# Tables split into one piece a unit, with all raw tables in memory at once, and 64-sample products behind the last Gram

## The chip, the core and the metric

The kernel runs on one core of one Trainium2 chip. It is one program for five engines, each with its own queue of instructions: TensorE (PE) multiplies matrices and transposes, VectorE (DVE) and ScalarE (ACT) copy and rectify, GpSimd (POOL) issues the gathers of table rows, and SyncE (SP) issues the other transfers. The engines are synchronised by semaphores that are written out by hand; nothing reorders an engine's instructions. The metric is the time of one execution on the device in microseconds; of several executions the median is given.

## The reference

For each of 2048 samples, 32 rows of 256 numbers are looked up, one from each of 32 tables; the dot products of all pairs of rows, with 16 dense features, go through three layers:

```python
e = jnp.stack([tbl_0[ids[:, 0]], ..., tbl_31[ids[:, 31]]], axis=1)   # 2048 x 32 x 256
z = dots[:, iu, ju]            # dots = einsum('bnd,bmd->bnm', e, e), pairs i < j: 496 numbers
h = jnp.concatenate([z, dense_ctx], axis=1)                          # 512 numbers
h = jnp.maximum(h @ W_top1 + b_top1, 0.0)                            # 512
h = jnp.maximum(h @ W_top2 + b_top2, 0.0)                            # 256
y = h @ W_top3                                                       # 1
```

## The kernel before

**Blocks, units, tiles.** The samples are worked through in 32 blocks of 64 (the code's `t`); two blocks are a tile (`n`, 16 of them). A unit (`u`) is four fields of a block: two gathers by GpSimd (line 229, 128 rows of 1 KB each), four transposes on TensorE into `ps_turn` (line 242), one copy by ScalarE into `cols` (line 450). Blocks 0 to 3 have eight units, the others seven; the text writes (t,u). There are 228 units and 456 gathers. Gathers write one of eight buffers `rows`; a gather for unit x waits until unit x - 8 has been transposed (line 223). In the last block the units are cut so that each holds one half of the samples and eight fields.

**Picks.** From block 4 on, four small tables (1000 rows) are not gathered. Their rows are picked by TensorE: a one-hot matrix, which VectorE makes from ids that ScalarE spreads (lines 467, 570), is multiplied with the table, in two halves (`pick`, lines 271 and 273). Each table stands in memory as a high part and a low part of lower precision, so that the products keep the table's precision. The high part is a copy by ScalarE (`make_hi`, line 460). The low part is table minus high part, by two matmuls for each of four pieces of 512 columns (`split_table`, lines 257 and 259) and a copy by VectorE (line 635). The raw tables of 1 MB lie in memory that is used for other things later: two in `cols`, one in `stage`, and the fourth again in `stage`, loaded once the first three are split. `split_table` runs for a whole table at a time: tables 0 to 2 in (1,4) to (1,6), table 3 in (3,6), pieces alternating between two PSUM banks.

**Grams and layers.** While block t is transposed, TensorE makes the pair products (Gram) of block t - 1 in two to four parts, each between two units (line 293), and VectorE regroups them into `pairs` (line 583). When two blocks are there, the first layer of the tile (line 326, weights `w1_sb`, 2 MB) runs in an odd block at unit 1, and the second (line 340) and third (line 348) in the next block at units 0 and 4. ScalarE rectifies after the first (line 488), VectorE after the second (line 594) and copies the score (line 602). All three use the bank `ps_l1`.

**The tail.** The last tile's first layer is done in three pieces of samples: 64 samples (block 30), and 32 and 32 (the halves of block 31). Each piece's products with all 512 columns are accumulated in strips (`partial_layer1`, line 364), copied by VectorE (line 621), and the strips are summed by a matmul that also transposes (`sum_layer1`, line 373). The order on TensorE:

```python
                        if u == 4:
                            half_gram(0)
                            partial_layer1(0)      # 64 samples
...
            partial_layer1(1)
            half_gram(1)
            sum_layer1(0)
            sum_layer1(1)
            partial_layer1(2)
            sum_layer1(2)
            last_layer2()
```

## Time and profile before

| | |
|---|---|
| time, median of 3 runs (lowest, highest) | 601.79 us (601.14, 603.83) |
| profiled execution: its own time, its span | 603.46 us, 601.7 us |
| busy: TensorE, its weight loads | 524.6 us (87%), 460.3 us (77%) |
| busy: GpSimd, VectorE, ScalarE | 432.1 us (72%), 278.4 us (46%), 216.8 us (36%) |
| mean granted TensorE clock | 0.989 of full |
| chain that ended last | TensorE 70%, GpSimd 11%, transfers 10%, issue 7% |
| moved | 72.10 MB, of it 59.80 MB by the gathers |

The span goes from the first to the last instruction; the execution's own time is some 1.8 us longer, for what lies around it. A matmul's row in the profile begins when its operands are read, and it overlaps the next, so the distance between the starts of two rows says more than the sum of their lengths. GpSimd's row of a gather is the making of its descriptors; the rows of the table land later. The share of an engine is a mean over the whole span: what happens at one place is read from the timeline there.

### The profile page before, as it was taken

To read this page: it belongs to the slowest core of one execution; us is meant where nothing else is said; L and a number is where in the kernel's file an instruction comes from. 1 tells how busy PE (TensorE), PEld (TensorE's weight loads), DVE (VectorE), ACT (ScalarE), POOL (GpSimd) and SP (SyncE) were. 2 spreads that over 40 slices of the span, in tenths; PEclk is the share of its full clock that TensorE was granted. 3 is DMA by queue.
4 is the path that set the end of the run, shared out by engine and by line. 5 is a ranking of instruction groups with operands and counts; after the bars stand their busy time and mean duration, and the time that the engine had idled before them with its cause. 6 is when DMAs were issued, how large, how long until landed. Compare 5 with 4: busy or idle time off the path is not lost.

```text
span 601.7 us, 24854 instructions
## 1 busy us (share of the span) xinstructions
PE 524.6 (87%) x11402; PEld 460.3 (77%) x11402; DVE 278.4 (46%) x606; ACT 216.8 (36%) x423; POOL 432.1 (72%) x463
## 2 busy tenths in 40 slices
PE   1458998998989999999979889898988989898897
PEld 0234795897979798888969778797978879797765
DVE  3002752744555564726345552445555254434253
ACT  1223233333343443343323434233343433333552
POOL 6776577777777777777777777777777777777740
PEclk9999997999999999999999999899999999999998
DMA  5588453343434343343434343343434333333320
GB/s 146 191 233 230 124 149 108 109 121 109 123 110 124 111 122 112 111 122 108 125 110 124 110 119 113 108 124 110 124 108 122 110 107 107 109 107 110 106 74 1
DMA packets 26411, 72.10 MB, mean 120 GB/s; under 512 B 8426, under 2 KB 9338, under 8 KB 25680
## 3 DMA queue, kind: packets, MB, share of 16 engines
q0 software_dynamic: 21888, 59.80, 35.2%
q1 hardware_dynamic: 4420, 10.72, 5.7%
q8 instruction: 90, 1.47, 1.0%
q14 instruction: 13, 0.11, 0.1%
HBM read 70.48 MB, written 0.01 MB: 117 GB/s over the span
## 4 chain that ended last, share of the span: by engine, by line
PE 70%; POOL 11%; DMA 10%; issue 7%; DVE 1%; ACT 1%; SPq 0%; ACTq 0%
PE ps_l L326 18%; PE ps_turn L242 16%; PE ps_gram L293 12%; POOL rows L229 11%; DMA rows<-in_table,index 10%; PE ps_pick L271 7%; PE ps_pick L273 7%; PE ps_l L340 2%; PE ps_l L257 2%; PE ps_pick L257 1%; PE ps_l L348 1%; PE ps_l L364 1%; PE ps_pick L382 1%; PE ps_gram L310 0%; DVE pairs L583 0%
## 5 line engine op out<-in xcount | busy, mean ns | idle before, releaser
L229 POOL DMA_INDIRECT rows<-in_table,index x456 | 431.3, 946 | 147.2 <-issue 119.4
L450 ACT COPY cols<-ps_turn 128x512 f32<-128x512 f32 x221 | 128.4, 590 | 321.7 <-PE ps_turn L242 321.3
L583 DVE COPY pairs<-ps_gram 32x112 f32<-32x112 f32 (+1 forms) x484 | 181.5, 375 | 131.8 <-PE ps_gram L293 125.6
L242 PE MATMUL ps_turn<-identity,rows 128*128 128x128 f32 x912 | 147.7, 291 | 49.9 <-DMA rows<-in_table,index 49.4
L242 PEld LDWEIGHTS ps_turn<-identity,rows 128*128 128x128 f32 x912 | 102.7, 145 | 68.6 <-DMA rows<-in_table,index 46.9
L293 PE MATMUL ps_gram<-cols 128*32 128x32 f32 x7936 | 108.8, 201 | 20.3 <-issue 18.0
L293 PEld LDWEIGHTS ps_gram<-cols 128*32 128x32 f32 x7936 | 89.9, 111 | 46.0 <-issue 40.2
L570 DVE TENSOR_TENSOR one_hot<-ps_wide,row_number 125x2048 fp32r<-125x2048 f32 x28 | 63.9, 2282 | 115.9 <-ACT ps_wide L467 115.9
L271 PE MATMUL ps_pick<-one_hot,table_hi 125*128 125x256 f32 x448 | 115.2, 295 | 0.4 <-ACT stage L471 0.4
L326 PE MATMUL ps_l<-pairs,w_sb 128*128 128x128 f32 x960 | 109.9, 275 | 1.4 <-DVE score L602 1.4
L273 PE MATMUL ps_pick<-one_hot,table_lo 125*128 125x256 f32 x448 | 110.6, 284 | 0.0
L326 PEld LDWEIGHTS ps_l<-pairs,w_sb 128*128 128x128 f32 x960 | 108.5, 192 | 1.7 <-DVE pairs L583 1.7
L271 PEld LDWEIGHTS ps_pick<-one_hot,table_hi 125*128 125x128 f32 x448 | 86.0, 192 | 0.6 <-issue 0.6
L273 PEld LDWEIGHTS ps_pick<-one_hot,table_lo 125*128 125x128 f32 x448 | 86.2, 192 | 0.0
L471 ACT COPY stage<-ps_pick 128x512 f32<-128x512 f32 x28 | 30.6, 1092 | 37.2 <-PE ps_pick L273 37.2
L635 DVE CAST table_lo<-ps_l 125x512 fp32r<-125x512 f32 x8 | 5.5, 692 | 52.0 <-PE ps_l L259 52.0
L340 PE MATMUL ps_l<-hidden,w_sb 128*128 128x128 f32 x224 | 27.4, 275 | 0.0
L340 PEld LDWEIGHTS ps_l<-hidden,w_sb 128*128 128x128 f32 x224 | 26.1, 192 | 0.2 <-issue 0.2
L478 ACT COPY cols<-stage 128x512 f32<-128x512 f32 x28 | 17.5, 624 | 0.2
L488 ACT ACTIVATE hidden<-ps_l,b_sb 128x128 f32<-128x128 f32 x60 | 17.2, 377 | 0.0
L467 ACT CAST ps_wide<-pick_id 125x256 f32<-125x256 int32 x28 | 10.7, 383 | 5.5 <-DMA pick_id<-in_pick_ids 5.5
L594 DVE TENSOR_SCALAR hidden<-ps_l,b_sb 128x128 f32<-128x128 f32 x28 | 8.5, 347 | 0.5
(72 smaller groups left out, 138.8 us busy)
## 6 DMA issues: line engine op xcount, KB each, us to landing
rows<-in_table,index POOLq DMA_INDIRECT x456
pick_id<-in_pick_ids SPq DMA_DIRECT2D x14, 250.0 KB
w_sb<-in_w_t SPq DMA_DIRECT2D x1, 2048.0 KB, 23.5
cols<-in_tbl SPq DMA_DIRECT2D x2, 1000.0 KB
stage<-in_tbl SPq DMA_DIRECT2D x2, 1000.0 KB
w_sb<-in_W_top SPq DMA_DIRECT2D x1, 512.0 KB, 26.8
pairs<-in_dense_t SPq DMA_DIRECT2D x16, 8.0 KB
scores<-score SPq DMA_DIRECT2D x16, 0.5 KB
```

The source lines that it names most:

```text
L229: pool.indirect_dma_start(out=rows[x % ROWS][:, k, :], out_offset=None, in_=table, in_offset=bass.IndirectOffsetOnAxis(ap=index[:, t, i:i ...
L242: last = pe.transpose(ps_turn[x % TURNS][:, h, SPG * k:SPG * (k + 1), :], rows[x % ROWS][:, k, h * P:(h + 1) * P], identity[:, :])
L257: pe.matmul(ps_low[x % 2], identity[0:VP, 0:VP], raw_v[:, 512 * i:512 * (i + 1)], start=True, stop=False)
L271: pe.matmul(ps_pick[:, h, :], table_hi[:, j, c, h * P:(h + 1) * P], one_hot[q % 2][:, c, :], start=(c == 0), stop=False)
L273: last = pe.matmul(ps_pick[:, h, :], table_lo[:, j, c, h * P:(h + 1) * P], one_hot[q % 2][:, c, :], start=False, stop=(c == VC - 1))
L293: last = pe.matmul(ps_gram[b % 2][N_FIELDS * j:N_FIELDS * (j + 1), g, :], x, x, start=(h == 0), stop=(h == HALVES - 1))
L326: last = pe.matmul(ps_l1[:, m, :], w1_sb[:, c, m * P:(m + 1) * P], pairs[n % 2][:, c, :], start=(c == 0), stop=(c == KC - 1))
L340: last = pe.matmul(ps_late_l2[m] if n == TILES - 2 else ps_l1[:, m, :], w2_sb[:, c, m * P:(m + 1) * P], hidden1[:, c, :], start=(c == 0), ...
L450: act.copy(cols[t % COLS][:, :, :, FPU * u:FPU * (u + 1)], ps_turn[x % TURNS][:, :, :, :]).then_inc(cols_ready, 1)
L471: act.copy(stage[q // PICKS % 2][:, :, :, q % PICKS], ps_pick[:, :, :]).then_inc(stage_ready, 1)
L570: dve.tensor_tensor(one_hot[q % 2][:, :, :], ps_ids[0:VP, :].unsqueeze(1).broadcast_to([VP, VC, GROUP]), row_number[:, :].unsqueeze(2).bro ...
L583: last = dve.tensor_copy(pairs[n % 2][N_FIELDS * q:N_FIELDS * (q + 1), c0:KC, per * j + s0:per * j + s0 + FQ] .rearrange("p c g -> p g c") ...
```

## The change

The low part of a table is made in pieces, one piece behind the transposes of a unit: table 0 in (1,4) to (1,7), table 1 in (2,0) to (2,3), tables 2 and 3 in (3,0) to (3,7). All pieces use one PSUM bank, `ps_l1`, and ScalarE copies them out in place of VectorE. The four raw tables have places of their own, two in `stage` and two in `w1_sb`; so the weights of the first layer are loaded when the last piece is done, and the first layer of tile 0 moves from (3,1) to (4,6), its second and third layer to (5,1) and (5,3), and the first layer of tile 1 from (5,1) to (5,4). From block 6 on the order is as it was, up to block 30. There and in block 31 the Gram of the block before is made in one part at unit 0. In the tail, the products of 64 samples come behind the last half of the last Gram, and the three pieces change their order to 32, 64, 32.

```diff
+    def piece(t, u):
+        if t == 1 and u >= 4:
+            return u - 4
+        if t == 2 and u < 4:
+            return PIECES + u
+        if t == 3:
+            return 2 * PIECES + u
+        return -1
+
     def gram_parts(t):
         if t >= BLOCKS - 2:
-            return {0: (0, FQ // 2), 1: (FQ // 2, FQ)}
+            return {0: (0, FQ)}
...
-                     [cols[COLS - 1][:, h, :, :].rearrange("p s f -> p (s f)") for h in range(HALVES)] +
-                     [stage[1][:, :, :, :].rearrange("p h s j -> p (h s j)")] * 2]
+                     [stage[g][0:VP, :, :, :].rearrange("p h s j -> p (h s j)") for g in range(2)] +
+                     [w1_flat[:, 0:VC * D], w1_flat[:, VC * D:2 * VC * D]]]
...
-            sp.wait_ge(table_loaded[0], 16)
-            load_table(2)
-            sp.wait_ge(table_loaded[1], 16)
-            sp.dma_start(w1_sb[:, :, :], w1_t).then_inc(w1_loaded, 16)
+            for j in range(2):
+                sp.wait_ge(table_loaded[j], 16)
+                load_table(j + 2)
...
-            sp.wait_ge(low_done, 3 * PIECES)
-            load_table(3)
+            sp.wait_ge(ids_spread, 2)
+            load_ids(2)
+            sp.wait_ge(low_done, PICKS * PIECES)
+            sp.dma_start(w1_sb[:, :, :], w1_t).then_inc(w1_loaded, 16)
...
-            def split_table(j):
...
+            def split_piece(x):
+                j, i = x // PIECES, x % PIECES
+                if i == 0:
+                    pe.wait_ge(hi_ready, j + 1)
+                if x >= 1:
+                    pe.wait_ge(lo_ready, x)
...
-                    if t == 1 and u in (4, 5, 6):
-                        split_table(u - 4)
-                    if t == 3 and u == 6:
-                        split_table(3)
+                    if piece(t, u) >= 0:
+                        split_piece(piece(t, u))
...
-                    if 3 <= t < BLOCKS - 1 and t % 2 == 1 and u == 1:
+                    if t == BPG and u == UNITS - 1:
+                        layer1(0)
+                    if t == BPG + 1:
+                        if u == 1:
+                            layer2(0)
+                        if u == 3:
+                            layer3(0)
+                        if u == 4:
+                            layer1(1)
+                    if BPG + 2 < t < BLOCKS - 1 and t % 2 == 1 and u == 1:
                         layer1((t - 3) // 2)
...
                         if u == 4:
                             half_gram(0)
-                            partial_layer1(0)
                         if u == 5:
                             layer3(TILES - 2)
+            partial_layer1(0)
+            half_gram(1)
             partial_layer1(1)
-            half_gram(1)
             sum_layer1(0)
+            partial_layer1(2)
             sum_layer1(1)
-            partial_layer1(2)
             sum_layer1(2)
...
+            def take_lo(x):
+                j, i = x // PIECES, x % PIECES
+                act.wait_ge(low_done, x + 1)
+                act.copy(table_lo[:, j, :, :].rearrange("p c d -> p (c d)")[:, 512 * i:512 * (i + 1)], ps_low
+                         ).then_inc(lo_ready, 1)
...
                     evacuate(t, u)
+                    if piece(t, u) >= 0:
+                        take_lo(piece(t, u))
+                    if t == BPG and u == UNITS - 1:
+                        relu1(0)
+                    if t == BPG + 1 and u == UNITS - 1:
+                        relu1(1)
...
                 if t % 2 == 1 and t < JOBS:
                     make_one_hot(t)
-                if t == 3:
-                    take_lo(3)
-                if t % 2 == 0 and 4 <= t < BLOCKS:
+                if t == BPG + 1:
+                    relu2(0)
+                    take_score(0)
+                if t % 2 == 0 and BPG < t < BLOCKS:
                     relu2((t - 4) // 2)
                 regroup(t - 1)
...
```

The high parts are made by ScalarE before the copies of (1,3), (1,7), (2,6) and (3,2). The line numbers of the changed kernel differ by some 10: 253 for the transposes, 265 and 266 for a piece, 300 and 317 for Grams, 334, 347 and 355 for the three layers, 372 and 381 for products and sums of the tail.

TensorE's order in block 1, from the transposes of (1,4) on, before (the whole of table 0, then a part of the Gram and the next unit):

```order
L242 MATMUL ps_turn<-identity,rows 128x128 x4
L257 MATMUL ps_l<-cols,identity 125x512
L259 MATMUL ps_l<-table_hi,minus_identity 125x512
L257 MATMUL ps_pick<-cols,identity 125x512
L259 MATMUL ps_pick<-table_hi,minus_identity 125x512
L257 MATMUL ps_l<-cols,identity 125x512
L259 MATMUL ps_l<-table_hi,minus_identity 125x512
L257 MATMUL ps_pick<-cols,identity 125x512
L259 MATMUL ps_pick<-table_hi,minus_identity 125x512
L293 MATMUL ps_gram<-cols 32x32 x32
L242 MATMUL ps_turn<-identity,rows 128x128 x4
```

and the same place now, units (1,4) to (1,6):

```order
L253 MATMUL ps_turn<-identity,rows 128x128 x4
L265 MATMUL ps_l<-stage,identity 125x512
L266 MATMUL ps_l<-table_hi,minus_identity 125x512
L300 MATMUL ps_gram<-cols 32x32 x32
L253 MATMUL ps_turn<-identity,rows 128x128 x4
L265 MATMUL ps_l<-stage,identity 125x512
L266 MATMUL ps_l<-table_hi,minus_identity 125x512
L300 MATMUL ps_gram<-cols 32x32 x32
L253 MATMUL ps_turn<-identity,rows 128x128 x4
L265 MATMUL ps_l<-stage,identity 125x512
L266 MATMUL ps_l<-table_hi,minus_identity 125x512
```

Three of four pieces have moved behind later transposes. TensorE's order in block 5, from (5,1) to the end of the block and the second layer of tile 1, before:

```order
L242 MATMUL ps_turn<-identity,rows 128x128 x4
L326 MATMUL ps_l<-pairs,w_sb 128x128 x32
L242 MATMUL ps_turn<-identity,rows 128x128 x4
L293 MATMUL ps_gram<-cols 32x32 x32
L242 MATMUL ps_turn<-identity,rows 128x128 x4
L293 MATMUL ps_gram<-cols 32x32 x32
L242 MATMUL ps_turn<-identity,rows 128x128 x4
L293 MATMUL ps_gram<-cols 32x32 x32
L242 MATMUL ps_turn<-identity,rows 128x128 x4
L293 MATMUL ps_gram<-cols 32x32 x32
L242 MATMUL ps_turn<-identity,rows 128x128 x8
L340 MATMUL ps_l<-hidden,w_sb 128x128 x8
```

and now, from (5,1) to (5,5):

```order
L253 MATMUL ps_turn<-identity,rows 128x128 x4
L347 MATMUL ps_l<-hidden,w_sb 128x128 x8
L253 MATMUL ps_turn<-identity,rows 128x128 x4
L300 MATMUL ps_gram<-cols 32x32 x32
L253 MATMUL ps_turn<-identity,rows 128x128 x4
L355 MATMUL ps_l<-hidden,w_sb 1x128 x2
L300 MATMUL ps_gram<-cols 32x32 x32
L253 MATMUL ps_turn<-identity,rows 128x128 x4
L334 MATMUL ps_l<-pairs,w_sb 128x128 x32
L300 MATMUL ps_gram<-cols 32x32 x32
L253 MATMUL ps_turn<-identity,rows 128x128 x4
L300 MATMUL ps_gram<-cols 32x32 x32
```

The second and third layer of tile 0 stand in block 5 now, and the first layer of tile 1 has gone from (5,1) to (5,4). TensorE's order in the tail, from the first half of the last Gram on, before:

```order
L310 MATMUL ps_gram<-cols 32x32 x64
L364 MATMUL ps_l<-w_sb,pairs 64x512 x8
L242 MATMUL ps_turn<-identity,rows 128x128 x4
L348 MATMUL ps_pick<-hidden,w_sb 1x128 x2
L242 MATMUL ps_turn<-identity,rows 128x128 x4
L364 MATMUL ps_wide<-w_sb,pairs 32x512 x8
L310 MATMUL ps_gram<-cols 32x32 x64
L373 MATMUL ps_l<-fold,stage 128x64 x4
L373 MATMUL ps_gram<-fold,stage 128x32 x4
L364 MATMUL ps_turn<-w_sb,pairs 32x512 x8
L373 MATMUL ps_turn<-fold,stage 128x32 x4
L382 MATMUL ps_pick<-hidden,w_sb 128x128 x8
```

and now:

```order
L317 MATMUL ps_gram<-cols 32x32 x64
L253 MATMUL ps_turn<-identity,rows 128x128 x4
L355 MATMUL ps_pick<-hidden,w_sb 1x128 x2
L253 MATMUL ps_turn<-identity,rows 128x128 x4
L372 MATMUL ps_wide<-w_sb,pairs 32x512 x8
L317 MATMUL ps_gram<-cols 32x32 x64
L372 MATMUL ps_l<-w_sb,pairs 64x512 x8
L381 MATMUL ps_gram<-fold,stage 128x32 x4
L372 MATMUL ps_turn<-w_sb,pairs 32x512 x8
L381 MATMUL ps_l<-fold,stage 128x64 x4
L381 MATMUL ps_turn<-fold,stage 128x32 x4
L390 MATMUL ps_pick<-hidden,w_sb 128x128 x8
```

The products of 64 samples (64x512) have moved from in front of the last two units' transposes to behind the second half of the Gram, and a sum has moved behind the last products.

## Rows read from the trace of the kernel before

**Rows 1.** Timeline, GpSimd's gathers: start, length (us), line, operation, [idle before, releaser]
```profile
4.98 0.95 POOL L229 DMA_INDIRECT rows<-in_table,index  x1 [0.30 <-issue]
...
56.95 0.95 POOL L229 DMA_INDIRECT rows<-in_table,index  x1 [1.01 <-PE ps_turn L242]
...
132.61 0.94 POOL L229 DMA_INDIRECT rows<-in_table,index  x1 [0.56 <-PE ps_turn L242]
...
167.64 0.94 POOL L229 DMA_INDIRECT rows<-in_table,index  x1 [0.30 <-PE ps_turn L242]
...
578.96 0.96 POOL L229 DMA_INDIRECT rows<-in_table,index  x1 [0.30 <-issue]
```

**Rows 2.** Timeline, issue of w1's load, and transposes of (1,2) to (1,4)
```profile
34.16 0.35 SPq L189 DMA_DIRECT2D w_sb<-in_w_t  x1
...
38.08 1.11 PE L242 MATMUL ps_turn<-identity,rows 128*128 128x128 f32 x4 [2.19 <-DMA rows<-in_table,index]
...
42.45 1.12 PE L242 MATMUL ps_turn<-identity,rows 128*128 128x128 f32 x4 [2.25 <-DMA rows<-in_table,index]
...
47.70 1.11 PE L242 MATMUL ps_turn<-identity,rows 128*128 128x128 f32 x4 [3.03 <-DMA rows<-in_table,index]
```

**Rows 3.** Chain of waits in time order: start, us, gathers from issue to landing
```profile
34.99 12.67 DMA rows<-in_table,index
...
526.46 2.79 DMA rows<-in_table,index
```

**Rows 4.** Timeline, TensorE, first matmuls of two pieces in block 1
```profile
58.70 1.02 PE L257 MATMUL ps_l<-cols,identity 125*125 125x512 f32 x2
...
59.78 1.02 PE L257 MATMUL ps_pick<-cols,identity 125*125 125x512 f32 x2
```

**Rows 5.** Timeline, TensorE, blocks 4 to 7: transposes and layers
```profile
112.50 0.65 PE L242 MATMUL ps_turn<-identity,rows 128*128 128x128 f32 x4
...
118.42 0.60 PE L348 MATMUL ps_l<-hidden,w_sb 128*1 128x128 f32 x4
...
121.80 0.60 PE L242 MATMUL ps_turn<-identity,rows 128*128 128x128 f32 x4
...
124.59 7.31 PE L326 MATMUL ps_l<-pairs,w_sb 128*128 128x128 f32 x64
131.74 0.60 PE L242 MATMUL ps_turn<-identity,rows 128*128 128x128 f32 x4
...
139.37 1.95 PE L340 MATMUL ps_l<-hidden,w_sb 128*128 128x128 f32 x16
...
165.55 0.60 PE L242 MATMUL ps_turn<-identity,rows 128*128 128x128 f32 x4
```

**Rows 6.** Timeline, VectorE's second-layer result and one-hot, ScalarE's rectifying, blocks 4 and 5
```profile
113.40 0.61 DVE L594 TENSOR_SCALAR hidden<-ps_l,b_sb 128x128 f32<-128x128 f32 x2
...
133.27 2.29 DVE L570 TENSOR_TENSOR one_hot<-ps_wide,row_number 125x2048 fp32r<-125x2048 f32 x1 [8.22 <-ACT ps_wide L467]
...
134.57 1.15 ACT L488 ACTIVATE hidden<-ps_l,b_sb 128x128 f32<-128x128 f32 x4
```

**Rows 7.** Timeline, TensorE in the tail
```profile
580.29 3.65 PE L364 MATMUL ps_l<-w_sb,pairs 128*64 128x512 f32 x16
...
584.99 0.65 PE L242 MATMUL ps_turn<-identity,rows 128*128 128x128 f32 x4
...
587.32 1.30 PE L310 MATMUL ps_gram<-cols 128*32 128x32 f32 x128
...
590.86 1.92 PE L364 MATMUL ps_turn<-w_sb,pairs 128*32 128x512 f32 x16 [0.32 <-DVE pairs L611]
...
593.60 1.08 PE L373 MATMUL ps_turn<-fold,stage 128*128 128x32 f32 x8 [0.81 <-DVE stage L621]
...
595.23 3.18 PE L382 MATMUL ps_pick<-hidden,w_sb 128*128 128x128 f32 x16 [0.56 <-ACT hidden L556]
```

**Rows 8.** Stretch of the tail: busy us of TensorE, weight loads, VectorE, ScalarE, GpSimd; granted clock
```profile
595.00:597.00 2.00, 1.77 (x11) 1.77 (x12) 0.12 (x1) 0.18 (x1) 0.00 (x0) 0.73 0.00 0
```

More of the change, by code:

```diff
@@ L244, in transposes @@
                 last.then_inc(transposed, 1)
-            def split_table(j):
-                pe.wait_ge(hi_ready, j + 1)
-                if j == 3:
-                    pe.wait_ge(hidden1_ready, 1)
-                    pe.wait_ge(stage_ready, 2)
+            def split_piece(x):
[4 more added lines that the diff above has]
+                    pe.wait_ge(lo_ready, x)
                 raw_v = table_raw[j].rearrange("p c d -> p (c d)")
                 hi_v = table_hi[:, j, :, :].rearrange("p c d -> p (c d)")
-                for i in range(PIECES):
-                    x = PIECES * j + i
-                    if x >= 2:
-                        pe.wait_ge(lo_ready, x - 1)
-                    pe.matmul(ps_low[x % 2], identity[0:VP, 0:VP], raw_v[:, 512 * i:512 * (i + 1)],
-                              start=True, stop=False)
-                    pe.matmul(ps_low[x % 2], minus_identity[0:VP, 0:VP], hi_v[:, 512 * i:512 * (i + 1)],
-                              start=False, stop=True).then_inc(low_done, 1)
+                pe.matmul(ps_low, identity[0:VP, 0:VP], raw_v[:, 512 * i:512 * (i + 1)], start=True, stop=False)
+                pe.matmul(ps_low, minus_identity[0:VP, 0:VP], hi_v[:, 512 * i:512 * (i + 1)],
+                          start=False, stop=True).then_inc(low_done, 1)
             def pick(q, h):
@@ L373, in sum_layer1 @@
                     last = pe.matmul(ps_sum[i][m], partial[i][:, m * P:(m + 1) * P],
-                                     fold2[:, :] if i == 0 else fold[:, :], start=True, stop=True)
+                                     fold2[:, :] if i == 1 else fold[:, :], start=True, stop=True)
                 last.then_inc(summed, 1)
@@ L411, in _ @@
                         gram(t - 1, *gram_parts(t)[u])
-                    if 4 <= t < BLOCKS - 2 and t % 2 == 0 and u == 0:
+                    if BPG < t < BLOCKS - 2 and t % 2 == 0 and u == 0:
                         layer2((t - 4) // 2)
@@ L415, in _ @@
                         layer2(TILES - 3)
-                    if t >= 4 and t % 2 == 0 and u == (2 if t == BLOCKS - 2 else 4):
+                    if t > BPG and t % 2 == 0 and u == (2 if t == BLOCKS - 2 else 4):
                         layer3((t - 4) // 2)
@@ L540, in _ @@
                         spread_ids(t)
-                    if 3 <= t < BLOCKS - 1 and t % 2 == 1 and u == 3:
+                    if BPG + 2 < t < BLOCKS - 1 and t % 2 == 1 and u == 3:
                         relu1((t - 3) // 2)
@@ L629, in _ @@
             dve.wait_ge(numbers_ready, 1)
-            def take_lo(j):
-                for i in range(PIECES):
-                    x = PIECES * j + i
-                    dve.wait_ge(low_done, x + 1)
-                    dve.tensor_copy(table_lo[:, j, :, :].rearrange("p c d -> p (c d)")[:, 512 * i:512 * (i + 1)],
-                                    ps_low[x % 2]).then_inc(lo_ready, 1)
             make_one_hot(0)
@@ L663, in _ @@
             regroup_half(0)
+            take_score(TILES - 2)
             take_partial(0)
[L665 removed]
+            regroup_half(1)
             take_partial(1)
[L667 removed]
             take_partial(2)
```

40 lines of the change are left out of this document (17 added, 23 removed).

## The prediction

> **What bounds the kernel now.** I first read GpSimd's timeline, because every unit of work begins with its two gathers. Between the gather at 4.98 and the last one at 578.96 lie 454 steps [rows 1]. An undisturbed step is 0.95 us of work and 0.30 us of issue, 1.25 us. 454 of them are 567.50 us, and the rows span 573.98: GpSimd lost 6.48 us in all. Four of its waits for TensorE are longer than the normal 0.30 us, the first before 56.95 (1.01), the last before 132.61 (0.56), with the two largest between them; the four make up the loss. So the rate of issuing gathers sets the length of the program, and TensorE holds it up only when it is eight units behind, the number of row buffers. The three large waits fall in block 1, where the low parts of three tables stand between two transposes.
>
> Next I read TensorE's timeline against it. The chain of waits runs over TensorE alone from block 1 to the middle of the span, and over gathers and TensorE in turn after it: TensorE trails first, then it has caught up and waits for rows. So a microsecond saved on TensorE early is worth something only if the gathers can be issued sooner by it, and only up to the next place where TensorE is eight units behind. That next place is just after a first layer: in block 7 the transposes of unit 2 start at 165.55 and end near 166.15 [rows 5], and the gather that reuses their buffer starts at 167.64 [rows 1]. The slack there is 1.5 us. This number decides the forecast.
>
> **The change part by part, against the profiled execution.** All times are positions in its span; (t,u) is block t, unit u.
>
> Pieces of the tables. Before, two pieces start 1.08 us apart (58.70, 59.78) [rows 4]; sixteen of them are 17.3 us, and they stay on TensorE, one after the transposes of a unit. Block 3 gets eight: 8 x 1.08, eight transposes at 0.60 [rows 5], half a pick (two halves, two transposes and a Gram part lie from 112.50 to 118.42: 5.92 less 1.20 and 0.8, by two, 1.95) and a Gram (two times the 1.30 of half a one [rows 7] and some 0.7 for its four starts) make 18.7 us against 16 x 1.25 = 20.0 us of gathers. The copies of the low parts move to ScalarE, which the page's slices show idle for more than half of that time. So TensorE keeps pace in blocks 1 to 3, and the three large waits go: worth up to 6.4 us. What is late next is below.
>
> The load of w1. It was issued at 34.16 [rows 2]; now it waits for the last piece, in (3,7). The second gather of (3,7) starts at 4.98 + 62 x 1.25 = 82.5 and takes 2.79 us to land [rows 3], transposes and piece follow, with a us or two for what TensorE trails: it is issued near 88. While it ran before, the transposes, waiting for rows, started at 38.08, 42.45 and 47.70: 9.62 us for two units that are issued in 5.00, 4.6 us lost. I take 4.9 us for the same load on undisturbed gathers (between 0 and the whole 12.67 us that a gather of that time took [rows 3], less 2.79). The second gather of (4,3) starts at 92.5, so its rows land at 92.5 + 2.8 + 4.9 = 100.2 instead of 95.3.
>
> The first tile's layers. From the transposes of (4,3) to those of (5,0) TensorE takes 121.80 - 112.50 = 9.3 us [rows 5]; the third layer in there hid in the wait for ScalarE's copy of a pick and its leaving gains nothing. Now the first layer, 7.15 us from its first matmul to the next transposes (124.59 to 131.74), comes in behind (4,6). So (5,0) starts at 100.2 + 9.3 + 7.15 = 116.65. It was 121.80, but then the second and third layer (1.8 and 0.53: rows of 1.95 and 0.60, pipelined) were done. From (5,0) to the second layer of tile 1 it was 139.37 - 121.80 = 17.57 us. Block 5 now adds those 2.3 us, and two waits. The third layer stands behind the transposes of (5,3) and needs VectorE's second-layer result, which VectorE makes after the one-hot of pick 5; that needs the ids which ScalarE spreads after (5,2). From transposes to the end of the one-hot it was 133.27 + 2.29 - 131.74 = 3.8 us, then 0.61 for the result [rows 6]: 4.45 us after (5,2) starts, of which TensorE fills 2.0 (two transposes, a quarter of the Gram): a wait of 2.5 us. And tile 1's first layer, now in (5,4), leaves ScalarE's 1.15 us of rectifying behind the last copy of the block, so the second layer at (6,0) waits 0.3 to 1.15 us. Sum: 17.57 + 2.3 + 2.5 + 0.3 to 1.15 = 22.7 to 23.5. The second layer of tile 1 starts at 139.3 to 140.2, where it was 139.37.
>
> So TensorE is where it was, or 0.8 us later, when it comes to block 7, and the gather at 167.64 can move by 1.5 us or 0.7 us only. I take 1.0 us. Block 5 itself would allow more: the gather after (5,5), whose transposes end near 136.3, was due at 133.7 on an undisturbed schedule, 2.5 lost, 3.9 kept. Later first layers have more slack. Queued behind the waiting third layer are the Grams and transposes of block 5; behind the waiting load, on SP, dense rows and ids that are needed a block later.
>
> The bounds of this term: without any delay by the load the arrival of (4,6) at 99.98 + 2.79 = 102.8 sets the start, transposes, half a pick and the layer follow, (5,0) comes at 112.5, 4.1 us sooner, and block 7 allows 5.1. With a landing of 12.67 us for (4,6) the opposite happens (the slower rival).
>
> The tail. Before, the 64-sample products run at 580.29 for 3.65 us and the last transposes start at 584.99, although the last gather, issued at 578.96, lands near 581.8 by the row of 2.79 [rows 3, 7]. From those transposes to the last second layer it was 595.23 - 584.99 = 10.24 us. Now the transposes start at 581.8 to 582.1. Behind them stand transposes 0.6, 32-sample products 1.8, half a Gram 1.25, the 64-sample products 3.6, a sum 0.9, products 1.9, sums 0.9 and, to the layer, 595.23 - 593.60 = 1.63: 12.6 us. The layer starts at 594.4 to 594.7, gain 0.5 to 0.8, I take 0.6. The regrouping by VectorE and ScalarE hides under the 64-sample products, which are longer than the two sums that hid it all but 0.32 us [rows 7]. Were the rows as late as before, the tail would lose 12.6 - 10.24 = 2.4 us. The two whole Grams at unit 0 end their regrouping about 1 us sooner; the last rows arrive later anyway, so this is nothing.
>
> The clock. In the stretch 595 to 597 the granted clock is 0.73 of full [rows 8], a fall from the 2.4 to the 1.2 GHz level inside it, after TensorE had waited 0.81 and 0.56 us [rows 7]; the last second layer takes 3.18 us where the same sixteen matmuls of tile 1 take 1.95 [rows 5]. In the new tail products and sums close these gaps but for the 0.5 us before the layer. I take the higher level to the end of that layer: 1.2 us. The Trainium skill ("TensorE: Matmul & The Clock Gate", What's actually happening) says that the throttled state is the default and activity releases it; by that the fuller tail keeps 1.95 us, by the row alone it stays 3.18.
>
> Sum: 1.0 + 0.6 + 1.2 = 2.8 us. The profiled execution, 603.46, would become 600.7; it lies 1.7 us above the median of the three runs, 601.79, which becomes 599.0.
>
> **The rivals.** *The load disturbs less.* The pairs at 38.08 to 47.70 also had a table in the same queue, whose end may be part of their delay. With half of the 4.9 us, (4,6) arrives at 105.3, (5,0) at 114.9, 1.7 us sooner, and block 7 allows 2.7: 2.7 + 1.8 = 4.5, 597.3; with none 5.1 + 1.8 = 6.9, 594.9. Against it: the delay begins as the load is issued, and not with the tables from 3 us on.
>
> *The tail gives nothing.* The clock falls anyway or the last rows land later: 1.0 and no more, 600.8; with the 2.4 us paid in full 603.2. For it: the 64-sample products leave a place where waiting hid part of them.
>
> *Slower: the load lands in the gathers' only margin.* If (4,6) meets the 12.67 us of [rows 3], its rows arrive at 112.7, transposes, half a pick and the layer follow, and (5,0) starts at 122.3, 5.7 us after my figure. The gather of block 7 then starts near 172.3, 4.6 later than before, and this stays to the end. With the tail's 0.6 to 1.8 gained, 604.6 to 605.8, 605.1. It decides once (5,0) is later than some 117.8, from where the gathers lose. Against it: that row began with the tables' backlog, which (4,6) won't have.
>
> *The pieces stall.* With one bank, each piece waits for ScalarE's copy of the piece before. The next unit's transposes (0.60) and, in half of block 3, a Gram part cover the copy; if 0.3 us stays open in the four units without one, that is 1.2 us, and the 1.3 us of room there takes it: no time of its own.
>
> **How the numbers follow.** What a measurement can't tell from no change is 0.5%, 3.0 us: 598.8 to 604.8. The forecast, 599.0, has 0.52, own range 597.6 to 601.0, and 0.23 of it falls below 598.8. The weaker disturbance has 0.25 (0.21 faster), the empty tail 0.15 (all the same), the slower rival 0.08 (0.05 beyond 604.8). Faster 0.44, same 0.51, slower 0.05. The range from 595.4 to 602.6 takes in most of the weaker disturbance and of the empty tail and leaves out the slower rival.
>
> **What would show it.** No wait of GpSimd over 0.5 us before 100 us; transposes of block 4 waiting for rows while w1 loads; the first layer of tile 0 starting near 109.5; a wait of 2 to 3 us at the third layer of tile 0; GpSimd waiting for TensorE near 133 and again near 166; the last gather at about 578. In the tail the 64-sample products behind the last Gram without a gap, and the last second layer in about 2 us. I am wrong if GpSimd's last gather is before 576 (the load disturbs less), or after 580, or if the last layer still takes 3 us.

## The result, and the profile after

The changed kernel takes 605.9 us (median of 9 runs, 602.48 to 607.56) against 603.3 us for the kernel before on the same chip: a ratio of 1.0049 (1.0029 to 1.0068). The forecast of 599.0 us, range 595.4 to 602.6, was wrong, and wrong in its sign: a gain of 0.5% was forecast, a loss of 0.5% came, and the time lies outside the range. In the profiled execution the span is 600.7 us and the mean granted clock 0.991.

The first thing that I read again was GpSimd. Timeline of its gathers after the change (columns as in [rows 1]):

```profile
132.47 0.94 POOL L240 DMA_INDIRECT rows<-in_table,index  x1 [0.30 <-issue]
138.64 0.94 POOL L240 DMA_INDIRECT rows<-in_table,index  x1 [5.22 <-PE ps_turn L253]
...
164.90 0.95 POOL L240 DMA_INDIRECT rows<-in_table,index  x1 [0.30 <-issue]
167.88 0.94 POOL L240 DMA_INDIRECT rows<-in_table,index  x1 [2.04 <-PE ps_turn L253]
...
579.06 0.96 POOL L240 DMA_INDIRECT rows<-in_table,index  x1 [0.30 <-issue]
```

The waits before 100 us are gone, as forecast, and the two new ones stand where the forecast put them, near 133 and 166 us. Only their size is off: steps of 6.17 and 2.98 us against 1.25 undisturbed, so 4.92 + 1.73 = 6.65 us lost. Before, the long steps lost 6.40 us (the 6.48 of the prediction takes in every step), and 5.5 were forecast. A second profile of the same kernel (the run "again" below) loses 6.46 + 2.60 = 9.06 us, and its last gather is at 581.68 us. One profile is one execution, and this first one was the fastest of the nine runs; below I use both.

Why they are that long is on TensorE's timeline (and SyncE's for the load of w1), blocks 1 to 4:

```profile
45.19 1.12 PE L253 MATMUL ps_turn<-identity,rows 128*128 128x128 f32 x4 [1.11 <-DMA rows<-in_table,index]
...
58.45 0.66 PE L253 MATMUL ps_turn<-identity,rows 128*128 128x128 f32 x4 [0.19 <-DMA rows<-in_table,index]
...
94.02 1.04 PE L253 MATMUL ps_turn<-identity,rows 128*128 128x128 f32 x8
...
94.21 0.33 SPq L206 DMA_DIRECT2D w_sb<-in_w_t  x1
```

Rows were late before TensorE was. The transposes of (1,4) waited for rows until 45.19 us, and those of (2,1) until 58.45 (in the second profile the last such wait is that of (1,4), until 45.26). The second gather of (2,1) starts at 4.98 + 34 x 1.25 = 47.5, and by the row of 2.79 [rows 3] its rows would land at 50.3. They were 8 us late, in the stretch in which the raw tables were loaded (the core's transfers ran at 186 to 201 GB/s from 40 to 65 us and at 105 to 124 GB/s from 65 to 90). From there to (4,0) TensorE needed 94.02 - 58.45 = 35.57 us for 15 units, 2.37 each, where the gathers need 2.50: it gained 0.13 us a unit and did not make the delay up. So w1's load was issued at 94.21 us, not near 88.

Blocks 4 and 5, against [rows 5]:

```profile
97.80 0.66 PE L253 MATMUL ps_turn<-identity,rows 128*128 128x128 f32 x4
...
100.30 0.31 PE L300 MATMUL ps_gram<-cols 128*32 128x32 f32 x10
102.42 1.19 PE L300 MATMUL ps_gram<-cols 128*32 128x32 f32 x70 [1.81 <-issue]
103.59 1.12 PE L253 MATMUL ps_turn<-identity,rows 128*128 128x128 f32 x4
...
110.61 7.31 PE L334 MATMUL ps_l<-pairs,w_sb 128*128 128x128 f32 x64
117.75 0.60 PE L253 MATMUL ps_turn<-identity,rows 128*128 128x128 f32 x4
...
126.73 0.80 PE L355 MATMUL ps_l<-hidden,w_sb 128*1 128x128 f32 x3 [2.52 <-DVE hidden L619]
...
128.54 1.12 PE L253 MATMUL ps_turn<-identity,rows 128*128 128x128 f32 x4
129.45 7.64 PE L334 MATMUL ps_l<-pairs,w_sb 128*128 128x128 f32 x64
...
141.60 2.05 PE L347 MATMUL ps_l<-hidden,w_sb 128*128 128x128 f32 x16 [1.28 <-ACT hidden L509]
```

(4,3) starts at 97.80 us and didn't wait for rows. While w1 is loaded, a Gram of 80 matmuls stops behind the tenth for 1.81 us, for nothing that the profile names ("issue"). And behind both gaps, this one and the 2.52 us at the third layer, transposes take 1.12 us instead of 0.60 to 0.66. The stretches of 2 us there (busy us of TensorE, weight loads, VectorE, ScalarE, GpSimd; then granted clock, transfers' share, GB/s) show why:

```profile
102.00:104.00 2.00, 1.58 (x72) 1.39 (x72) 0.34 (x2) 0.00 (x0) 1.39 (x3) 0.70 0.75 248
104.00:106.00 2.00, 2.00 (x11) 2.00 (x10) 1.93 (x6) 0.59 (x1) 1.60 (x2) 0.50 0.54 154
128.00:130.00 2.00, 2.00 (x49) 1.94 (x41) 0.06 (x1) 0.31 (x1) 1.39 (x3) 0.50 0.44 142
```

The clock is at its lower level, 0.50, behind each gap, with TensorE busy all the time. In the tail, against [rows 7]:

```profile
582.17 0.65 PE L253 MATMUL ps_turn<-identity,rows 128*128 128x128 f32 x4
583.52 1.92 PE L372 MATMUL ps_wide<-w_sb,pairs 128*32 128x512 f32 x16 [0.70 <-DVE pairs L636]
...
586.49 3.65 PE L372 MATMUL ps_l<-w_sb,pairs 128*64 128x512 f32 x16
...
595.46 2.05 PE L390 MATMUL ps_pick<-hidden,w_sb 128*128 128x128 f32 x16 [0.56 <-ACT hidden L581]
```

The last transposes and the last second layer's 2.05 us came as forecast, but the 32-sample products wait 0.70 us for VectorE's regrouping of the first half Gram.

### The profile page after: what moved, and what is told of

Read it like the earlier page. It is cut to its first block, busy times and chain, and to the rows that moved or that the text cites. A ratio compares the mean times of both kernels' runs of the same rounds, so it can differ in the third digit from the quotient of the medians.

```text
span 600.7 us, 24854 instructions
## 1 busy us (share of the span) xinstructions
PE 522.2 (87%) x11402; PEld 459.5 (76%) x11402; DVE 267.0 (44%) x590; ACT 225.0 (37%) x439; POOL 432.0 (72%) x463
## 4 chain that ended last, share of the span: by engine, by line
PE 66%; POOL 12%; DMA 9%; issue 9%; ACT 2%; DVE 1%; SPq 0%; ACTq 0%
PE ps_l L334 17%; PE ps_turn L253 14%; POOL rows L240 12%; PE ps_gram L300 12%; DMA rows<-in_table,index 9%; PE ps_pick L278 8%; PE ps_pick L280 8%; PE ps_l L347 2%; PE ps_l L265 2%; PE ps_l L355 1%; DVE pairs L608 1%; PE ps_l L372 1%; ACT pairs L520 0%; PE ps_l L266 0%; ACT stage L492 0%
## 5 line engine op out<-in xcount | busy, mean ns | idle before, releaser
L300 PE MATMUL ps_gram<-cols 128*32 128x32 f32 x7936 | 110.4, 201 | 26.0 <-issue 23.8
L266 PE MATMUL ps_l<-table_hi,minus_identity 125*125 125x512 f32 x16 | 13.3, 830 | 0.0
L480 ACT CAST table_lo<-ps_l 125x512 fp32r<-125x512 f32 x16 | 9.4, 588 | 8.7 <-PE ps_l L266 8.7
```

Source lines behind the costliest of these rows:

```text
L300: last = pe.matmul(ps_gram[b % 2][N_FIELDS * j:N_FIELDS * (j + 1), g, :], x, x, start=(h == 0), stop=(h == HALVES - 1))
```

## The experiments

Ratios are to the kernel before on the same chip, with a 95% interval. The loss of GpSimd is the sum over its steps after 30 us that are longer than 1.30 us, less 1.25 us each (6.4 us in the kernel before).

**Which half of the change costs.** Four runs: the changed kernel again; its front alone (tables, w1's load, layers) with the tail of before; its tail alone on the kernel before; and the changed kernel with the last whole Grams in two parts again, as before:

```diff
-            return {0: (0, FQ)}
+            return {0: (0, FQ // 2), 1: (FQ // 2, FQ)}
```

*again:* 

> The changed kernel once more, unchanged, for a second profile. Its first profile (span 600.7 us, the fastest of nine runs) does not explain a median of 605.9. Theory 1 (the front): the load of w1 meets instruction fetches and late rows in block 4, and in most runs the first layer of tile 0 comes later than 110.6, so GpSimd loses more than the 6.6 us of the first profile: last gather at 581 to 583, ratio 1.003 to 1.007. Theory 2 (the tail): the last gather stays near 579, and the extra time lies behind it, in waits of whole Grams for instructions and a granted clock that falls: from the last gather to the end 25 us and more, where the first profile has 21.6.

*front_only:* 

> The kernel before with the new pieces, raw tables, load of w1 and order of blocks 4 and 5; Grams of blocks 30 and 31 in two parts and the old tail. Theory 1: the loss is all here, ratio 1.004 to 1.008, GpSimd's two large waits near 133 and 166 together over 6.4 us. Theory 2: 0.998 to 1.001, as the sum of GpSimd's waits is the old one.

*tail_only:* 

> The kernel before with whole Grams at unit 0 of blocks 30 and 31 and the new order of the tail. Theory 1: gains the clock's 1.1 us, loses 0.2 elsewhere: ratio 0.997 to 0.999. Theory 2: 1.003 to 1.006.

*grams_split:* 

> The changed kernel with the Grams of blocks 30 and 31 in two parts again, all else changed. Theory 1: as the changed kernel within 0.1%, since the last rows arrive later than the Grams end. Theory 2: faster than the changed kernel by 0.2 to 0.5%, as the waits for instructions of 1.63 and 1.17 us inside the whole Grams get smaller.

Measured: again 1.0056 (1.0034 to 1.0077), front_only 1.0057 (1.0032 to 1.0082), tail_only 1.0014 (0.9999 to 1.0029), grams_split 1.0045 (1.0028 to 1.0063). So the front makes the loss, theory 1. The tail alone, forecast at 1.8 us or 0.3% of gain, shows none; it lies between what the two theories gave it. front_only has the old order of the tail, and yet its last second layer takes the 2.05 us of the new one:

```profile
596.18 2.05 PE L389 MATMUL ps_pick<-hidden,w_sb 128*128 128x128 f32 x16 [0.56 <-ACT hidden L580]
```

So the 3.18 us of [rows 7] does not come in every execution of the old order. It comes in more than one: both_old_tail (below), the third profile with that order, has

```profile
594.44 2.83 PE L391 MATMUL ps_pick<-hidden,w_sb 128*128 128x128 f32 x16 [0.56 <-ACT hidden L582]
```

at a granted clock that falls to 0.50 there. All twelve profiles with the new order have 2.05 us. In grams_split the last transposes waited 0.85 us for rows, which covers the regrouping, and the products follow without a wait:

```profile
585.02 0.66 PE L253 MATMUL ps_turn<-identity,rows 128*128 128x128 f32 x4 [0.85 <-DMA rows<-in_table,index]
585.61 1.92 PE L372 MATMUL ps_wide<-w_sb,pairs 128*32 128x512 f32 x16
...
597.55 2.05 PE L390 MATMUL ps_pick<-hidden,w_sb 128*128 128x128 f32 x16 [0.56 <-ACT hidden L581]
```

From those transposes to the layer it is 12.53 us, the forecast's 12.6; in the changed kernel 13.29.

**The two waits of block 5, and the late load.** no_waits takes the waits away by order alone, on VectorE and ScalarE; split_load gives w1's memory back in halves (table 3 lies in `stage`, tables 1 and 2 in the halves of `w1_sb`); both has the two edits; both_old_tail has them with the tail of before.

```diff
 no_waits (VectorE, ScalarE)
+                if t == BPG + 1:
+                    relu2(0)
+                    take_score(0)
                 if t % 2 == 1 and t < JOBS:
                     make_one_hot(t)
-                if t == BPG + 1:
-                    relu2(0)
-                    take_score(0)
...
-                    if t == BPG + 1 and u == UNITS - 1:
+                    if t == BPG + 1 and u == UNITS - 2:
                         relu1(1)
...
 split_load (SyncE)
-            sp.wait_ge(low_done, PICKS * PIECES)
-            sp.dma_start(w1_sb[:, :, :], w1_t).then_inc(w1_loaded, 16)
+            for g in range(2):
+                sp.wait_ge(low_done, (g + 2) * PIECES)
+                sp.dma_start(w1_sb[:, KC // 2 * g:KC // 2 * (g + 1), :],
+                             w1_t[:, KC // 2 * g:KC // 2 * (g + 1), :]).then_inc(w1_loaded, 16)
```

*no_waits:* 

> The changed kernel, but VectorE makes the second-layer result and takes the score of tile 0 before the one-hot of pick 5 instead of after it, and ScalarE rectifies tile 1's first layer one unit earlier. In the changed kernel TensorE waits 2.52 us at the third layer of tile 0 and 1.28 us at the second layer of tile 1; both waits should be gone. Theory A (late load: TensorE trails in blocks 2 and 3, w1 is issued at 94 to 95.5 us instead of 88, and block 5 starts 1 to 2.5 us later than forecast): the 3.8 us come off what GpSimd gives back, 6.6 to 9.1 us now, so 3 to 5 us stay lost, nearly all of it near 133 us, and the ratio to the kernel before is 0.9975 to 1.000. Theory B (the two waits alone make the loss): GpSimd's loss falls below that, to 3 us or less, and the ratio is 0.996 or less. Theory C (instruction fetch of TensorE while bulk data moves sets the pace): other waits take the place of these two, the loss stays above 6 us, ratio 1.003 or more.

*split_load:* 

> The changed kernel, but the raw tables lie so that w1's memory is free in halves: its first half is loaded behind the last piece of the second table (unit 3 of block 2), its second half behind the last piece of the third (unit 3 of block 3), instead of all of it behind the last piece of the fourth (unit 7 of block 3). Both waits of block 5 stay. Theory A: the load no longer delays the gathers of block 4, block 5 starts 2 to 5 us earlier, at 113 to 116 us, GpSimd loses 2 to 4 us less than the 6.6 to 9.1 of the changed kernel, ratio 0.998 to 1.002. Theory B (the waits of block 5 alone): the second layer of tile 1 starts where it started, ratio 1.003 to 1.007. The other way: the first half now disturbs gathers while TensorE trails already, the pieces end later and nothing is gained.

*both:* 

> Both edits, of no_waits and of split_load, on the changed kernel. If they add up (theory A), GpSimd loses 1 to 3 us in all, the profiled span is 595 to 598 us and the ratio 0.991 to 0.996. If the waits alone count (theory B), this equals no_waits. If instruction fetch sets the pace (theory C), it stays above 1.000.

*both_old_tail:* 

> Both edits on the kernel that has the new front and the tail of before (64-sample products ahead of the last rows, last Grams in two parts). The tail alone measured 1.0014 (0.9999 to 1.0029), so this is level with both or 0.1 per cent faster; if the new tail gains what the forecast gave it (1.8 us), this is 0.3 per cent slower than both.

Measured: no_waits 0.9947 (0.9928 to 0.9965), split_load 1.0024 (1.0002 to 1.0047), both 0.9937 (0.9913 to 0.9962), both_old_tail 0.9958 (0.9938 to 0.9977). no_waits gained more than theory A gave it, 0.010 to 0.011 by the ratios or 6 to 6.6 us, although w1 was issued at 94.93 us as late as ever and the waits were 3.8 us; its ratio, and GpSimd's loss of 1.07 + 0.85 us, are those of theory B. In split_load, though, block 5 starts at 115.36 and the second layer of tile 1 at 139.42, as theory A has it and B has not. So neither holds alone. no_waits' TensorE timeline, from the third layer of tile 0 to the second of tile 1:

```profile
125.03 0.49 PE L355 MATMUL ps_l<-hidden,w_sb 128*1 128x128 f32 x3
...
126.67 7.31 PE L334 MATMUL ps_l<-pairs,w_sb 128*128 128x128 f32 x64
...
137.03 2.00 PE L347 MATMUL ps_l<-hidden,w_sb 128*128 128x128 f32 x16
```

From the third layer to the second it is 12.0 us, where the changed kernel's second profile has 128.20 to 143.40, 15.2 us: 3.2 less, of which the second wait is only 1.28. The other 1.9 us is work that ran faster without the first wait in front of it. In split_load the stall and the low clock near 102 us are gone, the first layer of tile 0 starts at 108.21 instead of 110.61 to 112.08, and GpSimd loses 2.36 + 2.68 = 5.04 us. With both edits the gains do not add: both is level with no_waits within the intervals, since GpSimd has little left to lose. In its profile the long steps that are left are these two, 2.22 and 1.63 us, which is 1.35 us lost in all:

```profile
135.10 0.94 POOL L242 DMA_INDIRECT rows<-in_table,index  x1 [1.27 <-PE ps_turn L255]
...
162.96 0.94 POOL L242 DMA_INDIRECT rows<-in_table,index  x1 [0.68 <-PE ps_turn L255]
```

both_old_tail, with the old tail, is 0.2% slower than both, nearer to the 0.3% of the forecast's tail than to level; the intervals overlap.

**The price of the load, of the clock, and of the tail.** eighth_load loads only the last eighth of w1 behind the last piece (`w1_sb[:, KC - 1:KC, :]`; its first layers compute on other weights, and VectorE sets that memory to zero before the raw tables come). keep_busy puts matmuls that nobody reads into the wait at the third layer. order_only is the kernel before with the tail's new order, but the whole Grams in two parts. both_grams_split is both, with the whole Grams in two parts.

```diff
 keep_busy (18 matmuls) and keep_busy5 (5)
                         if u == 3:
+                            pe.wait_ge(stage_ready, PICKS)
+                            for _ in range(18):
+                                pe.matmul(ps_pick[:, 0, :], identity[:, :], w1_sb[:, 0, 0:GROUP], start=True, stop=True)
                             layer3(0)
```

*eighth_load:* 

> The changed kernel, but behind the last piece only one eighth of w1 (256 KB of 2 MB) is loaded; the rest of w1 is never loaded (w1's memory is zeroed at the start and holds raw tables in its place), so the first layers compute on other weights. Everything else stays, the waits of block 5 too. Theory A2 (the late load costs TensorE a stalled Gram at unit 3 of block 4, 1.8 to 2.05 us, and the low clock behind it, some 1.5 to 2 us more): the stall and the clock's fall at 100 to 108 us go, the first layer of tile 0 starts 3 to 4 us earlier, at 107 to 109 us, GpSimd loses 2.5 to 4 us less, ratio 0.999 to 1.002, level with split_load (1.0024). Rival (the load is only moved, TensorE trails anyway): first layer at 110 to 112 us, ratio 1.004 to 1.007. If the load delayed rows by the 4.9 us of the forecast and these set TensorE, the gain is nearer 5 us.

Measured 0.9985 (0.9966 to 1.0004): theory A2, slightly more than it said, and clear of the changed kernel's interval. There is no stall, and (4,3) comes no earlier than with the whole load, but the first layer does:

```profile
99.15 0.66 PE L255 MATMUL ps_turn<-identity,rows 128*128 128x128 f32 x4
...
101.65 0.90 PE L302 MATMUL ps_gram<-cols 128*32 128x32 f32 x80
...
108.32 7.31 PE L336 MATMUL ps_l<-pairs,w_sb 128*128 128x128 f32 x64
```

From (4,3) to the first layer it is 9.17 us, the 9.3 of the forecast; in the changed kernel 12.81 (its second profile: 99.10 to 112.08, 12.98). So the load costs 3.6 to 3.8 us here, half of it the stalled Gram and the rest slower work behind it; TensorE waited for no rows. Late rows are not ruled out, though. In front_only the step is 11.54 us, the stall 1.58, and the transposes of (4,4) then wait for rows that were gathered just after w1's load had been issued at 94.23:

```profile
94.99 0.95 POOL L240 DMA_INDIRECT rows<-in_table,index  x1 [0.30 <-issue]
...
103.54 0.66 PE L253 MATMUL ps_turn<-identity,rows 128*128 128x128 f32 x4 [0.18 <-DMA rows<-in_table,index]
```

These rows took 8.5 us, 5.8 more than 2.79. In the other profiles with the whole load TensorE came to (4,4) later than 103.54 and did not have to wait.

*keep_busy:* 

> The changed kernel with 18 matmuls of 256 columns (about 0.12 us each, 2.1 us in all) on data that nobody reads put ahead of the third layer of tile 0, into TensorE's wait of 2.52 us for VectorE; the wait itself stays, the third layer starts where it started. Theory D (the wait costs twice: TensorE idles 2.5 us, its granted clock then falls to 0.50 for 2 to 4 us, and the first layer of tile 1 takes 7.6 to 8.7 us instead of 7.31): the clock stays at 1.00 through 124 to 140 us, the first layer takes 7.3 us, the second layer of tile 1 comes 1 to 2 us earlier, GpSimd loses 1 to 2 us less than in the changed kernel, ratio to the kernel before 1.002 to 1.004 (changed kernel 1.0056). Rival (what no_waits gained beyond its 3.8 us came from elsewhere, such as instruction fetch): clock or first layer as in the changed kernel, ratio 1.0045 to 1.007.

*keep_busy5:* 

> The run keep_busy again with 5 filling matmuls instead of 18: each took 0.44 us and not 0.12, so that 18 outlasted the wait by 5.4 us; 5 of them are 2.2 us and fit into the wait of 2.52 us. Theory D (the clock that falls behind the wait is part of the loss): the clock stays at 1.00 from 124 to 140 us, from the third layer of tile 0 to the second layer of tile 1 it takes 13.4 us as with 18 matmuls and not 15.2 as in the changed kernel, and the ratio to the kernel before is 1.002 to 1.004 (changed kernel 1.0056, both waits gone 0.9947). Rival (the wait alone counts, the clock's part is hidden by the gathers): ratio 1.005 or more.

Measured: keep_busy 1.0094 (1.0060 to 1.0128), a miss in time: each filling matmul took 0.44 us, so the 18 lasted 7.9 us and the third layer came at 133.48 us, 5.3 later than in again. The clock did stay at 1.00, and from the third layer to the second it took 13.40 us. Sized rightly, keep_busy5 gives 1.0033 (1.0014 to 1.0051), inside what theory D said, though the interval just reaches the rival's 1.005:

```profile
125.50 2.32 PE L422 MATMUL ps_pick<-w_sb,identity 128*128 128x256 f32 x10
128.18 0.49 PE L355 MATMUL ps_l<-hidden,w_sb 128*1 128x128 f32 x3 [0.36 <-DVE hidden L622]
...
129.31 0.66 PE L253 MATMUL ps_turn<-identity,rows 128*128 128x128 f32 x4
129.80 7.31 PE L334 MATMUL ps_l<-pairs,w_sb 128*128 128x128 f32 x64
...
141.58 2.05 PE L347 MATMUL ps_l<-hidden,w_sb 128*128 128x128 f32 x16 [1.28 <-ACT hidden L512]
```

and its stretch of time behind the third layer, to be set beside the third row of the stretches above:

```profile
128.00:130.00 2.00, 1.82 (x74) 1.73 (x75) 0.40 (x2) 0.00 (x1) 1.48 (x2) 1.00 0.42 123
```

The third layer starts where it did (128.18, in again 128.20), and the stretch behind it is 13.40 instead of 15.20 us. In all six profiles that keep the wait of 2.52 us it is 14.87 to 15.37, in both that fill it 13.40: 1.5 to 2.0 us of work at the lower clock. In the time of the whole kernel this would be 0.2 to 0.3%; the ratios differ by 0.2% (1.0033 against 1.0049 and 1.0056), and their intervals overlap.

*order_only:* 

> The kernel before, with the tail's new order alone: 64-sample products behind the last Gram, but the last two whole Grams still in two parts at units 0 and 1. Theory T (the whole Gram makes TensorE wait 0.6 to 0.7 us for regrouped pairs ahead of the 32-sample products, and eats the order's gain): this is 0.1 to 0.15 per cent faster than the tail alone (1.0014), ratio 0.9995 to 1.0005, no wait ahead of the 32-sample products. Rival (the 64-sample products at the end are what costs): ratio 1.001 to 1.003 as with the tail alone. By the forecast's tail term of 0.6 us without the clock's 1.2: 0.999.

*both_grams_split:* 

> The kernel called both (waits of block 5 gone, w1 in two halves; 0.9937) with the last two whole Grams in two parts again. Theory T: the wait of 0.63 us ahead of the 32-sample products goes, ratio 0.992 to 0.994, the best so far. Rival: level with both, 0.9937, because the last units then wait for rows instead.

Measured: order_only 0.9986 (0.9968 to 1.0004), both_grams_split 0.9923 (0.9895 to 0.9951). The direction is theory T's, its mechanism falls: both kernels still wait ahead of the 32-sample products (0.62 and 0.93 us), since it is the half Gram whose regrouping they wait for, not the whole one.

The runs let two parts of the tail be set apart, order and whole Grams. The new order alone is ahead in all three pairs of kernels that differ in nothing else: order_only against the kernel before (0.9986), grams_split against front_only (1.0045, 1.0057), both_grams_split against both_old_tail (0.9923, 0.9958). That is 0.7 to 2.1 us gained. The whole Grams are behind in all three: 1.0056 (again) against 1.0045, 1.0014 against 0.9986, 0.9937 against 0.9923, which is 0.7 to 1.7 us lost. No pair is clear of noise by itself, so both are likely and not shown, and why the whole Grams should cost anything is open. both_grams_split is the fastest kernel of this study, 0.8% below the kernel before and about 1.3% below the change as it was made.

## Why the prediction was wrong

**What bounds the kernel: right.** GpSimd's gathers are the clock of the program, the waits of block 1 went, and the new ones stand at the units that the forecast named. In thirteen of the fifteen profiles the span less GpSimd's loss is 594.0 to 596.5 us, for losses from 1.35 us (both) over 6.65 and 9.06 (the changed kernel) to 11.42 (keep_busy); the two others are both_old_tail and order_only, 598.9 and 598.1. But one profile does not stand for its runs: front_only's loses 6.55 us, as much as the kernel before, and its runs take 3.4 us more by the ratio; both_grams_split's was the slowest of its seven runs and loses 4.92 us, with a Gram stopped for 2.09 us at 144.57, although the kernel is the fastest. Part of the gap between before and front_only is the end of the traced execution of before, at a low clock [rows 8]: 22.7 us from its last gather to the end of the span, 21.8 in front_only with the same tail. The rest is not accounted for.

**"TensorE keeps pace in blocks 1 to 3", load "near 88": this step failed first.** The count of TensorE's work was right (18.7 us for block 3; the changed kernel took 19.4, from 74.6 to 94.0), but it started from rows on time. They were 8 us late at (2,1), and a lead of 0.13 us a unit does not make that up. So w1 was issued at 94.21 and not near 88, and the load fell on (4,4), not on (4,3).

**The load's 4.9 us as late rows: taken from a delay that was not the load's alone, near in size by luck.** The prediction took the delay of (1,2) to (1,4) for the price of w1's load, against the rival because "the delay begins as the load is issued". It does not. The first line is of the kernel before, ahead of the issue at 34.16 [rows 2]; the second is of the changed kernel, where w1 isn't loaded until 94.21:

```profile
33.55 2.35 PE L242 MATMUL ps_turn<-identity,rows 128*128 128x128 f32 x8 [1.63 <-DMA rows<-in_table,index]
...
38.00 1.11 PE L253 MATMUL ps_turn<-identity,rows 128*128 128x128 f32 x4 [1.89 <-DMA rows<-in_table,index]
```

(1,0) waits until 33.55 for rows gathered at 4.98 + 16 x 1.25 = 25.0 and due at 27.8. And from (1,2) to (1,4) the changed kernel takes 45.19 - 38.00 = 7.2 us without w1, where 9.6 were taken before: 2.2 us are lost there, and not 4.6, with only tables and small loads behind them. In block 4 the load's price, 3.6 to 3.8 us and 2.4 in front_only, came as a stalled Gram and the clock's fall behind it, with rows about as late in the one profile that shows it. Since (4,3) itself came at 97.80 and not 100.2, the errors nearly cancel: the first layer starts at 110.61 to 112.08, forecast 109.5. (5,0) comes at 117.75 to 119.22, at or beyond the 117.8 that the slower rival named as the point from which the gathers lose. That rival had the place and the end right, and its 605.1 us is near the 605.9 measured, but by luck: its mechanism, 12.67 us for the rows of (4,6), did not come. They were gathered at 99.96, and their transposes were done at 108.2 without a wait: 8.3 us at most.

**The wait at the third layer: 2.5 forecast, 2.52 measured, but priced at its own length.** In no_waits it is 18.38 us from (5,0) to the second layer of tile 1, in the changed kernel 23.85 to 24.18, so the two waits cost 5.5 to 5.8 us; the forecast gave them 2.8 to 3.65. What it left out is the work at the lower clock behind the first, 1.5 to 2.0 us. The stretch as a whole was to be 22.7 to 23.5, only 0.35 to 1.5 us less than it is, because the rest of it came out shorter than the forecast's 17.57 + 2.3 = 19.9. With (5,0) late by 1.1 to 2.6 us, the second layer comes at 141.60 to 143.40 instead of 139.3 to 140.2. That uses up the slack of 1.5 us in block 7, of which 1.0 was to be gained: the gather there starts at 167.88, in the second profile at 170.31, and not before 167.64. Neither cause makes the loss alone. Without the whole load behind the pieces (eighth_load), or without the two waits (no_waits), the kernel is no slower than before.

The Trainium skill ("TensorE: Matmul & The Clock Gate", What's actually happening) says that the throttled state is the default and that activity releases it. The traces agree: 0.50 behind the 2.52 us gap, 1.00 in keep_busy5, which fills it. I weighed that for the tail and not here, though in [rows 7, 8] a fall follows gaps of 0.81 and 0.56 us.

**The pieces: right.** No long wait of GpSimd falls into blocks 1 to 3 any more; ScalarE's copy is waited for 0.60 us at (2,0) (1.07 in the second profile) and 0.23 to 0.24 us elsewhere.

**The tail: 0.6 forecast, about 0 measured.** From the last gather to the last second layer it is 16.40 us, before 16.27. What failed is that the regrouping hides: I looked at the second half's, and it does; the first half's was hidden by the 64-sample products that the change took away, 0.6 to 0.9 us where TensorE doesn't wait for rows instead. And the whole Grams, put at nothing, likely take back what the order gains.

**The clock: 1.2 forecast from one execution, size open.** The direction holds: the low clock at the last second layer came in two of three profiles of the old order and in none of twelve of the new one. But front_only shows the old order at the higher clock too, and where the clock fell it cost 1.13 us (3.18 against 2.05) and 0.78 us (2.83). A term that comes in some executions only moves the median by less than that; by how much, no run shows.

Forecast 1.0 + 0.6 + 1.2 = 2.8 us of gain; measured 2.6 us of loss. By the runs the front, forecast at 1.0 of gain, loses 3.4 us (front_only), and the tail, forecast at 1.8 of gain, makes -0.8 (tail_only) to +1.3 us (both against both_old_tail). Each of these has an interval of about 1 us or more to either side, so they need not add up to the 2.6.

## What to carry to other kernels

Price a wait of the matrix engine at its length plus the slow work behind it: here 2.5 us cost about 4.3. Moving two VectorE operations ahead of a third took the wait and the slow work away; filling the gap with idle matmuls can give back only the slow work, 1.8 us. Before adding a bulk load, ask what runs while it lands, and move it to where an engine has slack, in parts if memory comes free in parts. Before pricing a load from a delay, look whether the delay is there ahead of the load. Do not size a term from one profile: the clock fell in two executions of the old tail and not in a third.

## What was not expected of the hardware

While w1 is loaded (transfers 0.91 to 0.99 busy, 350 to 412 GB/s from 96 to 102 us), TensorE stops inside a Gram for 1.81 to 2.05 us without any named wait. All seven profiles with the whole load have such a stop there, of 1.58 to 2.12 us; eighth_load and split_load have none. But in both and both_grams_split, which have the load in halves, the Gram one unit earlier stops for 1.57 and 1.26 us (until 99.35 and 100.06), when the transfers are down to 115 to 131 GB/s, and in the changed kernel one stops for 2.12 us until 246.70 with no load near. So the load's part in the stop is likely and not shown. That TensorE waits for its instructions behind the load's packets would fit, but no run shows it.

The granted clock needs no long gap: the 1.81 us before 102.42 were followed by 0.50 in the next stretch of 2 us. And a row of 1.00 does not always mean full speed. In the changed kernel the transposes at 45.19 above take 1.12 us too, at a granted clock of 1.00, and the first two matmuls of the piece behind them take nearly twice the time of the next piece's:

```profile
46.10 1.92 PE L265 MATMUL ps_l<-stage,identity 125*125 125x512 f32 x2
...
49.62 1.02 PE L265 MATMUL ps_l<-stage,identity 125*125 125x512 f32 x2
...
45.00:50.00 5.00, 4.81 (x76) 3.03 (x77) 0.00 (x0) 1.35 (x3) 3.78 (x5) 1.00 0.57 186
```

So the slow work behind a wait is read from the lengths of the rows, and the clock's row only goes with it.
